# Graph mixer on eight cores: flipped diagonal tiles of rows 8 to 15 loaded, rows 4 to 7 loaded in one more piece, new instruction orders

**Profiler page.** One profiled execution on the slowest core, in us unless ns is written; L12 is line 12 of the kernel. 1 busy time (PEld: TensorE's weight loads), 2 busy tenths in 40 slices (PEclk: granted clock), 3 DMA queues, 4 the chain that ended last, 5 costly groups with the idle time before them and its releaser, 6 DMA issues.

```text
span 173.7 us, 3509 instructions; the slowest of 8 cores (171.8 to 173.7 us)
## 1 busy us (share of the span) xinstructions
PE 153.0 (88%) x1008; PEld 69.4 (40%) x1008; DVE 105.4 (61%) x367; ACT 67.4 (39%) x227; POOL 16.1 (9%) x25
## 2 busy tenths in 40 slices
PE   0383989789999999998999999999999999999940
PEld 0351535344545553353333333333333335346620
DVE  2887999689899987175620174473046268504754
ACT  3377799968988658612200121010012110012120
POOL 2000011111116424600000000000000000000000
PEclk9997599999999999999999999999999999999998
DMA  5899999999999869999991000000000000000021
GB/s 73 243 315 311 302 335 325 308 311 339 302 303 310 263 145 341 380 306 327 271 312 67 0 4 0 0 0 4 0 0 2 4 0 0 0 0 4 4 91 30
DMA packets 13074, 27.49 MB, mean 158 GB/s; under 512 B 1920, under 2 KB 6016, under 8 KB 13056
## 3 DMA queue, kind: packets, MB, share of 16 engines
q1 hardware_dynamic: 13056, 27.27, 50.2%
HBM read 26.74 MB, written 0.52 MB: 157 GB/s over the span
## 4 chain that ended last, share of the span: by engine, by line
PE 67%; DMA 10%; SPq 9%; DVE 5%; ACT 4%; issue 3%; POOL 1%; DVEq 0%; ACTq 0%; POOLq 0%
PE acc L468 43%; DMA k_upper<-upper 10%; PE acc L425 6%; SPq L341 5%; PE turned L408 4%; PE acc L428 4%; PE gates L468 4%; SPq L339 3%; PE turned L449 2%; ACT adjacency L545 2%; PE gates L389 1%; PE gates L397 1%; DVE x_residual L756 1%; POOL node_scale L653 1%; PE turned L446 1%
## 5 line engine op out<-in xcount | busy, mean ns | idle before, releaser
L468 PE MATMUL acc<-adjacency,k_upper 128*64 128x512 f32 (+1 forms) x384 | 77.1, 558 | 0.4 <-DVE k_upper L774 0.4
L468 PEld LDWEIGHTS acc<-adjacency,k_upper 128*64 128x64 f32 x384 | 27.0, 137 | 45.9 <-issue 43.6
L701 DVE SCALAR_TENSOR_TENSOR k_upper<-k_upper,adjacency 128x512 f32<-128x512 f32 (+3 forms) x40 | 23.7, 608 | 1.9 <-DVE k_upper L685 0.9
L545 ACT ACTIVATE adjacency<-turned 128x256 f32<-128x256 f32 (+1 forms) x64 | 23.2, 379 | 2.4 <-PE turned L408 2.4
L428 PE MATMUL acc<-k_upper,degree_h 128*64 128x512 f32 (+3 forms) x80 | 22.9, 544 | 0.4 <-ACT degree_h L572 0.3
L685 DVE TENSOR_TENSOR k_upper<-k_upper,adjacency 128x512 f32<-128x512 f32 (+3 forms) x36 | 21.0, 597 | 3.3 <-DMA k_upper<-upper 3.3
L535 ACT ACTIVATE adjacency<-gates 128x512 f32<-128x512 f32 (+3 forms) x40 | 20.8, 542 | 4.0 <-PE gates L389 3.6
L795 DVE SCALAR_TENSOR_TENSOR k_upper<-turned,k_upper 128x64 f32<-128x64 f32 x32 | 5.0, 221 | 27.7 <-PE turned L449 27.7
L553 ACT ACTIVATE product_out<-acc 128x512 f32<-128x512 f32 (+1 forms) x8 | 4.6, 569 | 43.7 <-PE acc L468 43.2
L408 PE MATMUL turned<-ident,k_upper 128*128 128x128 f32 x120 | 18.8, 289 | 1.2 <-DVE k_upper L701 0.9
L425 PE MATMUL acc<-adjacency,degree_h 128*64 128x512 f32 (+3 forms) x72 | 18.9, 531 | 0.2 <-ACT degree_h L572 0.2
(11 more groups left out here) (79 smaller groups left out, 116.6 us busy)
## 6 DMA issues: line engine op xcount, KB each, us to landing
adjacency<-lower SPq DMA_DIRECT2D x10, 512.0 KB, 10.8
k_upper<-upper SPq DMA_DIRECT2D x9, 512.0 KB, 14.8
adjacency<-upper SPq DMA_DIRECT2D x8, 512.0 KB, 13.8
k_upper<-upper SPq DMA_DIRECT2D x7, 256.0 KB, 12.8
adjacency<-upper SPq DMA_DIRECT2D x5, 256.0 KB, 10.7
adjacency<-lower SPq DMA_DIRECT2D x2, 448.0 KB, 10.8
adjacency<-lower SPq DMA_DIRECT2D x2, 384.0 KB, 11.0
adjacency<-lower SPq DMA_DIRECT2D x2, 320.0 KB, 10.7
```

The costliest lines, as they stand in the source:

```text
L468: m = nc.tensor.matmul(acc_of(n)[a * C:(a + 1) * C, :], h[l][:, j * C:(j + 1) * C], Wt[:, j, c * CH + k0 * P:c * CH + k1 * P], start=(j == ...
L545: copy = nc.scalar.activation(Wt[:, n, first * P:(first + k) * P], turned[:, f % TURNED, at:at + k * P], ACT.Copy, accum_out=rows[:, n, NC ...
L701: nc.vector.scalar_tensor_tensor(out=mine, in0=mine, scalar=1.0, in1=gate_place(m, c), op0=ALU.mult, op1=ALU.mult, accum_out=rows[:, m, c: ...
```

**Timings so far.**

| what | before |
|---|---|
| time, median of 3 | 174.24 us (173.75 to 174.89) |
| profiled execution: its own time, and its span in the trace | 175.56 us, 173.7 us |
| spans of the 8 cores | 171.8 to 173.7 us |
| TensorE busy | 153.0 us, 88% |
| VectorE busy | 105.4 us, 61% |
| ScalarE busy | 67.4 us, 39% |
| loads and stores of the main queue | 27.27 MB, 13056 packets |
| share of the chain that ended last: TensorE, DMA, DMA issue (SPq) | 67%, 10%, 9% |

**Reference program.**

```python
N, C = 2048, 64                                   # per core: x [N, C], adj [N, N], U [N, 16]
h = relu(layernorm(x))
Ws = 0.5 * (adj + adj.T)                          # the kernel adds tile (m, n) and flipped tile (n, m)
K = Ws * sigmoid(U @ U.T)
d = rsqrt(max(K.sum(-1), EPS))
x = x + w_scale * (K * d[:, None] * d[None, :]) @ h
g = h2 = relu(layernorm(x))
for l in range(3):
    g = relu(layernorm(adj.T @ (g @ W[l]) + b[l] + g) * gamma[l] + beta[l])
out = x + g
```

**Patch.** The host gives one more input, `diagonals`: the flipped diagonal tiles of rows 8 to 15, two blocks of 128 x 512 (256 KB each). They are loaded ahead of rows 8 and 12 into `product_out`, which is not in use until the contraction is done. For these eight rows `TENSOR_ORDER` has no `w` (turn the diagonal), and VectorE adds the loaded tile just ahead of the row's other addition, without a `w` of its own in `VECTOR_ORDER`. Rows 4 to 7 are loaded in three column pieces (up to 1024, 1536, 2048) instead of two. All three order strings are new; the counts of all other letters are as they were.

```diff
-    cuts = [[N // 2 if m < T // 2 else 3 * N // 4, N] for m in range(T)]
+    cuts = [[N // 2, N] if m < T // 4 else [N // 2, 3 * N // 4, N] if m < T // 2 else [3 * N // 4, N] for m in range(T)]
...
-    TENSOR_ORDER = ("RLRLgwgggtggggwgggtggttgggwg1gtttg0gtgwtg0gg1tgtwgt1gttg1tgwg0t0gtgw1tggtt0gtwgtg100gwtt"
-                    "t1wgt10ttwttw0101wttgtw1wtt0wt000001l1111")
-    VECTOR_ORDER = ("xRyaRwammaammawsmamvbaammsawammbamamwsaambmamawmsbamamaamwsbmaammsbawmaaammwsbmaammaswba"
-                    "mawmmsabmaswbmaawmmasbmawmawsmsbaawbsmbwsmbsb")
-    SCALAR_ORDER = ("LLUqssssesssssssUssessdessesesesdsseseedsesseedsesseesdesseedssesesdeseeedeseedeedsedsee"
-                    "eedededdd")
+    TENSOR_ORDER = ("RLRggwgggLggtggwggggtgtgtgtwg0t1ggtwtg1gtg0gttgwt1tg0gtwtgg1gtgttwgt00tgtgtgw101gttgt0tt"
+                    "g1101ttgtgt010gtt1ttt0000001l1111")
+    VECTOR_ORDER = ("xRyRaawmmaamvawmsmbamamamsbawmamaamwaammmsbamamawsbamamamwammsbamsbwamamaamswbmamamasbma"
+                    "msbamamasbmaammsambasmaambmsbsabsbmsb")
+    SCALAR_ORDER = ("LLUssssqssssesssssUdsessesdeeessesessedseeseedssessesessdeedesesesesdesedeedesedeeessdee"
+                    "ededsdedd")
...
+        flipped_diagonals = G.rearrange("p a k -> p (a k)")
...
+        diag_in = [sem(f"diagonals_in_{i}") for i in range(2)]
...
             for m in range(T):
+                if m >= TURNED_DIAGONALS and m % TC == 0:
+                    i = (m - TURNED_DIAGONALS) // TC
+                    sp.dma_start(flipped_diagonals[:, i * CH:(i + 1) * CH],
+                                 rows_of(diagonals, i * P * CH, CH)).then_inc(diag_in[i], 16)
                 for q in range(len(w_in[m])):
                     load_row(m, q)
...
             def add_transposed(u):
                 m, c = UNITS[u]
                 n = add_cols(m, c)
+                if c == m // TC and m >= TURNED_DIAGONALS:
+                    add_diagonal(m)
...
             def add_diagonal(m):
                 mine = Kt[:, row_at(m):row_at(m) + P]
-                dve.wait_ge(diag_turned, m + 1)
-                nc.vector.tensor_tensor(mine, mine, gates[:, DIAGONAL, 0:P], ALU.add).then_inc(diag_added, 1)
+                if m < TURNED_DIAGONALS:
+                    dve.wait_ge(diag_turned, m + 1)
+                    flipped = gates[:, DIAGONAL, 0:P]
+                else:
+                    at = (m - TURNED_DIAGONALS) * P
+                    wait_unit_in(dve, m, m // TC)
+                    dve.wait_ge(diag_in[at // CH], 16)
+                    flipped = flipped_diagonals[:, at:at + P]
+                nc.vector.tensor_tensor(mine, mine, flipped, ALU.add).then_inc(diag_added, 1)
```

More of the change, by code:

```diff
@@ L36, in beside_diagonal, with adjacency_mixer @@
     return max(lo, (m + 1) * P)
-def adjacency_mixer(nc, x, upper, lower, U, w_scale, W, bias, gamma, beta, out):
+def adjacency_mixer(nc, x, upper, lower, diagonals, U, w_scale, W, bias, gamma, beta, out):
     fp32, bf16 = mybir.dt.float32, mybir.dt.bfloat16
@@ L67, in adjacency_mixer @@
     DIAGONAL = 2
+    TURNED_DIAGONALS = HT
     TURNED = 3
@@ L118, in adds_up_to @@
         return sum(add_cols(*UNITS[v]) > 0 for v in range(u + 1))
-    TENSOR_ORDER = ("RLRLgwgggtggggwgggtggttgggwg1gtttg0gtgwtg0gg1tgtwgt1gttg1tgwg0t0gtgw1tggtt0gtwgtg100gwtt"
-                    "t1wgt10ttwttw0101wttgtw1wtt0wt000001l1111")
-    VECTOR_ORDER = ("xRyaRwammaammawsmamvbaammsawammbamamwsaambmamawmsbamamaamwsbmaammsbawmaaammwsbmaammaswba"
-                    "mawmmsabmaswbmaawmmasbmawmawsmsbaawbsmbwsmbsb")
-    SCALAR_ORDER = ("LLUqssssesssssssUssessdesessesesdsseseedsesseedsesseesdesseedssesesdeseeedeseedeedsedsee"
-                    "eedededdd")
+    TENSOR_ORDER = ("RLRggwgggLggtggwggggtgtgtgtwg0t1ggtwtg1gtg0gttgwt1tg0gtwtgg1gtgttwgt00tgtgtgw101gttgt0tt"
[4 more added lines that the diff above has]
+                    "ededsdedd")
     def in_order(order):
@@ L1002, in upper_blocks, with diagonal_blocks @@
         return np.concatenate([block.reshape(-1) for block in blocks])
+    def diagonal_blocks(a):
+        rows = range(a.shape[1] // 2, a.shape[1], P)
+        tiles = np.stack([a[m:m + P, m:m + P].T for m in rows]).reshape(2, -1, P, P)
+        return np.ascontiguousarray(tiles.transpose(0, 2, 1, 3)).reshape(-1)
     def lower_blocks(a):
         return np.concatenate([a[m * P:(m + 1) * P, lo:hi].reshape(-1) for m, lo, hi in lower_pieces(a.shape[1])])
-    cores = [{"x": by_partition(x[b]), "upper": upper_blocks(adj[b]), "lower": lower_blocks(adj[b]), **shared}
+    cores = [{"x": by_partition(x[b]), "upper": upper_blocks(adj[b]), "lower": lower_blocks(adj[b]),
+              "diagonals": diagonal_blocks(adj[b]), **shared}
              for b in range(CORES)]
```

**Estimate beforehand.** The prediction took TensorE to set the pace from about 40 us on, and the loads before that. It summed 174.24 - 1.4 (turns) - 0.4 (hole filled), nothing for the loads, to 172.4 us, range 170.8 to 174.2 us.

**After the run.** Change in run time: +1.7%.

| | before | after |
|---|---|---|
| time, median | 174.12 us (173.75 to 174.89, 4 runs) | 177.14 us (176.83 to 178.07, 4 runs) |
| ratio, 95% interval | | 1.0171 (1.0136 to 1.0206) |
| profiled execution: its time, span of its slowest core | 175.56, 173.7 us | 177.37, 174.5 us |
| mean span of the 8 cores in it | 172.5 us | 173.5 us |
| TensorE, VectorE, ScalarE busy | 153.0, 105.4, 67.4 us | 152.9, 106.0, 67.0 us |

The change made the kernel 3.0 us slower. Its slowest core took 174.8 us in the mean of four runs, and 2.5 us of a run lay outside that span; before, 1.9 us lay outside, which leaves 172.2 us of the median. So some 2.6 us of the loss are inside the spans and 0.5 us outside.

What follows compares the result with a forecast made beforehand.

Steps and rivals of the forecast that it cites:

- that lies on the path: eight turns, 1.4 us.: TensorE-bound part, up to the first product's end: removing eight diagonal turns of about 0.17 us each saves 1.4 us.
- TensorE has a store of work, so I count nothing for the loads.: Loads ahead of rows 8 and 12: turned tiles and contractions keep TensorE occupied meanwhile, so the delay counts as nothing.
- the 1.7 us that were estimated: Upper-row loads: 0.52 MB more at about 300 GB/s puts off the last upper row by 1.7 us.
- third piece and new orders fill the hole at 30 to 40 us, 0.4 us.: TensorE at 30 to 40 us: earlier middle columns of rows 4 to 7 fill part of 1.6 us lacking, saving 0.4 us.
- The way named to the other side: Path is the data's: late rows or ill-fitting orders end the stage 1.5 us later, about 175.7 us; slower chance 0.08.

Runs made afterwards that it cites:

- VectorE interleaved: The changed kernel with one string altered: from row 5 on, VECTOR_ORDER moves the next unit's addition ahead of a dependent multiply; 177.41 us, ratio 1.0128 (1.0073 to 1.0183).

**Why the prediction was wrong.**

The prediction was 172.4 us, faster; measured were 177.14 us, a ratio of 1.0171 (1.0136 to 1.0206). The main cause has two parts, the new orders and the two loads. The orders: two kernels with the loaded diagonals and two pieces for rows 4 to 7, run on one chip, differ only in the three order strings, and the new ones took the ratio from 1.0067 (1.0043 to 1.0091) to 1.0149 (1.0108 to 1.0191) and made the spans 1.7 us longer. The changed kernel without its loads says the same: 0.80% slower than before (0.53 to 1.07), spans 1.73 us longer, while its other parts, the third piece alone (ratio 1.0014) and the turns taken out alone (1.0020), made no difference that could be measured. The two loads of 256 KB: put into the kernel before with nobody using their data, they cost 0.74% (0.44 to 1.04), 0.76 us of it in the spans. The two factors, 1.0080 and 1.0074, make 1.0155, inside the interval of the change. That is one way to share out the loss and not the only one, as the costs do not add in every combination (see what stays open). Against them stands a gain that did not come.

- **Step "that lies on the path: eight turns, 1.4 us."** This step failed. With the eight turns taken out and nothing loaded, the time was 1.0020 of before (0.9987 to 1.0054) and the cores' mean span only 0.34 us shorter. TensorE was busy 9.76 of 10 us there, and that was read as TensorE setting the pace. Its order is fixed, though, and the turns it does next need VectorE's multiply and banks that ScalarE has copied out: without the diagonal turns it only reached those waits earlier (for the multiply 0.42 us instead of 0.04, for ScalarE's copies 0.56 instead of 0.25, mean of 8 cores). In all its idle time at 30 to 70 us grew by 0.39 us, which is part of the 1.1 us that are missing; where the rest went no run shows. The Trainium skill, Trainium Kernel Development and Optimization, section Performance Expectations, calls matmul busy time a bad metric for how close a kernel is to roofline, because matmuls are pipelined. The trace agrees with the verdict on that number: at 97.6% busy in 50 to 70 us, less work for TensorE brought next to nothing. The reason found here is another one, its waits for the other engines.
- **Step "TensorE has a store of work, so I count nothing for the loads."** It failed too. With the two loads alone the last upper load was issued at 55.2 instead of 53.5 us in the mean of the cores of the profiled executions, the 1.7 us that were estimated, and the spans were 0.76 us longer. The store did not cover that delay everywhere: at 50 to 60 us TensorE waited 0.49 us for rows instead of 0.04 (mean of 8 cores), on the slowest core 1.4 us for one. In the other direction there was nothing: with 0.52 MB less than before the ratio was 0.9993 (0.9966 to 1.0020). So only lateness showed.
- **Step "third piece and new orders fill the hole at 30 to 40 us, 0.4 us."** The hole was filled (9.89 us busy instead of 8.36 on the slowest cores), but it was that large on one core only (in the mean 9.46 before, 9.70 after), and every later stretch got emptier: 9.26, 8.90 and 8.89 us busy of 10 from 40 to 70 us instead of 10.00, 9.76 and 9.75. TensorE waited 2.1 us for the multiply (0.04 us before), and 2.0 us when the loads were taken out of the change, where neither the third piece alone (0) nor the turns taken out alone (0.42) had such waits, so the new orders bring them. With the loads such waits came under the old orders too, 1.2 us with two pieces and 1.7 with three. In the mean of the cores its idle time at 30 to 70 us went from 1.44 to 3.06 us (profiled executions).
- **The way named to the other side** was this one: rows later, orders that fit worse, the turns saved turned into idle time. It came closest: later rows and orders that fit worse both cost, and the turns saved gave next to nothing. Its size was too small, 175.7 us against 177.14, as it had 1.5 us for all of it, and it was given a chance of 0.08. Where it says that the path is the data's it missed as well: earlier rows brought nothing.

What did not explain it: VectorE's multiply directly behind the addition that it needs. The new order has 18 such pairs instead of 8, and on the slowest core 2.7 us of waits for itself instead of 0.9. With eight of these pairs drawn apart, the waits fell from 2.9 to 1.4 us in the mean of the cores, and the kernel took 177.41 us all the same. Nor did the mean of TensorE's granted clock over the span: it was 0.979 in the change, 0.977 without its loads and 0.974 to 0.976 in the executions of the kernel before on the three chips.

What stays open. First, which of the three strings costs, and why TensorE's waits for the multiply came with them. A dip of the granted clock that the new orders move into a stretch full of work (20 to 30 us) was not tested apart; behind 30 us TensorE's idle time alone was 2.0 us longer in the change without its loads than in the kernel with the third piece alone (2.72 and 0.76 us, one chip, mean of 8 cores), about as much as the 1.85 us by which its first `leave` came later. Second, why the costs do not add: the new orders added 0.8% to the kernel with the loaded diagonals alone (1.0067 to 1.0149), but nothing clear where the third piece was there as well (1.0156 to 1.0171); and with the loaded diagonals and the old orders the third piece cost 0.9% (1.0067 to 1.0156), as slow as the whole change, while alone it cost nothing that could be measured (1.0014). Third, about 0.5 us of the 3.0 lies outside the cores' spans: a run's time less its slowest core was 1.9 us for the kernel before, on every chip, and 2.5 for the change. It was 2.3 and 2.7 us in two kernels without the further input, so that input is not the reason. All six changed kernels of the first two chips had 2.3 to 2.7 us, and all three of the last one, among them the change without its loads, 1.9 to 2.0, so the half of the lost time that went with the loads may be too large by this 0.5 us. No run showed the reason.

**What to carry to other kernels.**

Before an instruction is taken out of an engine that looks full, look at what the next instructions of that engine wait for, and whether the engine beside it is nearly as full: here, with VectorE 9.6 of 10 us busy beside TensorE's 9.8, eight turns were worth 0.3 us instead of 1.4. Where loads run at a DMA share of 1.0 and the consumers keep up only just, bytes added ahead of the last rows are paid for even if bytes taken out would bring nothing. And a wait that grows between two traces is not yet a cause: take it away alone before believing it. A new order of the instructions is a change of its own, to be measured apart from what it comes with: here it made the spans 1.7 us longer beside the loaded diagonals.

**What the runs showed of the hardware that was not expected.**

- On VectorE a multiply that waits for the addition right before it stood idle for 0.17 us in the timeline (the bracket), and for 2.7 us in 15 such waits of the whole run: of two whole-width operations the dependent one starts 0.86 us after the other (49.48 to 50.34), an independent one 0.62 us after (50.34 to 50.96), on the slowest core after the change.

```profile
49.48 0.69 DVE L695 TENSOR_TENSOR k_upper<-k_upper,adjacency 128x512 f32<-128x512 f32 x1
50.34 0.69 DVE L718 SCALAR_TENSOR_TENSOR k_upper<-k_upper,adjacency 128x512 f32<-128x512 f32 x1 [0.17 <-DVE k_upper L695]
50.96 0.08 DVE L718 DVE_READ_ACCUMULATOR k_upper<-k_upper,adjacency 128x1 f32 x1
50.96 0.69 DVE L695 TENSOR_TENSOR k_upper<-k_upper,adjacency 128x512 f32<-128x512 f32 x1
```

- The granted clock of TensorE, 1.00 at 30 to 70 us before and after (2.4 GHz), falls once early on, and where it falls went with the order: in the kernel before it was 0.79 at 10 to 20 us, where TensorE was idle for 3.4 of 10 us, and 0.93 at 20 to 30; after the change 0.91 and 0.82, and at 20 to 30 us TensorE was busy 9.7 of 10 (means of 8 cores). The clock lost by 70 us is the same, 2.8 us of full speed, but more of it falls where there is work. No run here isolated what that costs.
- The spans of the cores of one execution differ by about 2 us (171.8 to 173.7 before). Within one execution a core whose last upper load is issued later mostly ends later as well (correlation 0.78 before, 0.69 after, over 8 cores), but not always (with new orders and two pieces 0.09, with VectorE interleaved -0.42); the time is that of the slowest, so the spread between cores is part of it.
